# Local q, k and v projections: one whole float32 product in place of three products of parts

**Profiler page.** One profiled execution on the slowest core, in us unless ns is written; L12 is line 12 of the kernel. 1 busy time (PEld: TensorE's weight loads), 2 busy tenths in 40 slices (PEclk: granted clock), 3 DMA queues, 4 the chain that ended last, 5 costly groups with the idle time before them and its releaser, 6 DMA issues.

```text
span 425.7 us, 10302 instructions; the slowest of 8 cores (420.4 to 425.7 us)
## 1 busy us (share of the span) xinstructions
PE 398.3 (94%) x3726; PEld 276.9 (65%) x3726; DVE 322.7 (76%) x732; ACT 287.4 (68%) x573; POOL 185.0 (43%) x289
## 2 busy tenths in 40 slices
PE   7699987999998899999999989999999999999898
PEld 6444443456876676665545567776877777778687
DVE  4676998885318584888998979889889796976565
ACT  1315785776335368567578688798988888989642
POOL 6364681210101002214177759691949394662022
PEclk9757996999999999999999999999999999999999
DMA  6654320023000303022003043101010101010000
GB/s 145 138 126 131 87 64 16 3 50 133 2 0 2 77 0 80 7 77 67 17 3 78 3 107 108 40 2 39 2 40 2 38 4 38 2 39 15 3 12 26
DMA packets 26945, 19.42 MB, mean 46 GB/s; under 512 B 4208, under 2 KB 23664, under 8 KB 26896
## 3 DMA queue, kind: packets, MB, share of 16 engines
q1 hardware_dynamic: 24304, 17.59, 16.0%
q10 hardware_dynamic: 2592, 1.18, 1.1%
HBM read 8.60 MB, written 0.52 MB: 21 GB/s over the span
## 4 chain that ended last, share of the span: by engine, by line
PE 63%; DVE 15%; POOL 7%; issue 6%; ACT 5%; DMA 2%; SPq 1%; DVEq 0%; POOLq 0%; ACTq 0%
PE psum L85 17%; DVE attention_row_max L631 5%; PE psum L593 5%; PE psum L546 5%; PE psum L1919 4%; PE psum L1798 4%; PE psum L576 3%; POOL local_qk L1539 3%; PE psum L1297 3%; POOL local_rlength L1551 3%; PE psum L1318 3%; PE psum L1272 2%; PE psum L1219 2%; DVE local_terms L1363 2%; ACT local_prob_q L1491 2%
## 5 line engine op out<-in xcount | busy, mean ns | idle before, releaser
L631 DVE TENSOR_REDUCE attention_row_max<-psum 128x2 f32<-128x512 f32 x128 | 82.2, 684 | 20.1 <-PE psum L546 19.4
L675 ACT ACTIVATE attention_prob<-psum 128x512 f32<-128x512 f32 x128 | 72.5, 597 | 30.0 <-PE psum L576 26.6
L1539 POOL TENSOR_TENSOR local_qk<-local_terms 128x256 f32<-128x256 f32 x64 | 45.3, 728 | 28.9 <-DVE local_terms L1363 28.7
L1551 POOL TENSOR_TENSOR local_rlength<-local_length_held,base_minus_half 128x8 f32<-128x8 f32 x32 | 53.4, 1669 | 2.7
L1491 ACT ACTIVATE local_prob_q<-psum,local_bias,local_rlength 128x128 f32<-128x128 f32 x128 | 48.4, 463 | 4.7 <-DVE local_bias L1398 4.2
L85 PE MATMUL psum<-network_hid,network_h_parts 128*128 128x512 f32 x192 | 48.0, 400 | 1.6 <-DVE network_whole L976 1.6
L546 PE MATMUL psum<-attention_k_stack,attention_q_stack 64*128 64x256 bf16 x256 | 43.1, 293 | 6.0 <-DVE attention_row_max L631 2.8
L85 PE MATMUL psum<-local_w_qkv_parts,local_shifted_parts 128*128 128x512 f32 x144 | 45.8, 427 | 1.1 <-DVE local_shifted_parts L90 0.4
L576 PE MATMUL psum<-attention_q_stack,attention_k_stack 64*128 64x256 bf16 x256 | 40.5, 281 | 2.6 <-ACT attention_prob L675 2.1
L85 PEld LDWEIGHTS psum<-network_hid,network_h_parts 128*128 128x128 f32 x192 | 35.0, 188 | 10.8 <-DVE network_whole L976 2.0
L1363 DVE TENSOR_TENSOR local_terms<-psum,local_rotary 128x512 f32<-128x512 f32 x64 | 41.0, 682 | 1.3 <-ACT local_squares L1450 1.3
(11 more groups left out here) (223 smaller groups left out, 930.5 us busy)
## 6 DMA issues: line engine op xcount, KB each, us to landing
attention_q_stack<-attention_qk_part SPq DMA_DIRECT2D x48, 64.0 KB, 2.0
attention_k_stack<-attention_qk_part SPq DMA_DIRECT2D x30, 64.0 KB, 2.0
local_v_middle<-local_v SPq DMA_DIRECT2D x12, 132.0 KB, 2.3
local_w_qkv<-in_local_w_qkv SPq DMA_DIRECT2D x2, 768.0 KB, 6.7
attention_k_stack<-attention_qk_part ACTq DMA_DIRECT2D x18, 64.0 KB, 2.1
network_whole<-in_ffn_h SPq DMA_DIRECT2D x1, 1024.0 KB, 8.0
network_hid<-in_ffn_h SPq DMA_DIRECT2D x1, 1024.0 KB, 6.3
gated_w<-in_gated_w SPq DMA_DIRECT2D x2, 384.0 KB, 3.8
```

Source lines behind the costliest of these rows:

```text
L631: self.nc.vector.tensor_reduce(self.row_max[m % 2][:, :, 2 * u + e], self.scores_q[e], AX.X, ALU.max).then_inc(self.max_found, 1)
L675: self.nc.scalar.activation(self.prob[u % 4][:, e, :, :], self.scores_k[e], ACT.Exp, scale=float(HD) ** -0.5).then_inc(self.exp_done, 1)
L1539: nc.gpsimd.tensor_tensor(to[:, :, e, :], own[:, :, e, :], other[:, :, 1 - e, :], ALU.add).then_inc(self.added, 1)
L1551: nc.gpsimd.tensor_tensor(self.rlength[m % T_RING][:, use, :], self.length2_held[:, use, :], self.consts["minus_half"][:, 0:LHEADS], ALU.p ...
```

**Old kernel.**

| what | before |
|---|---|
| median of 3 runs | 426.91 us |
| the profiled execution's own time | 427.6 us |
| its span, slowest core | 425.7 us |
| spans of the 8 cores | 420.4 to 425.7 us |
| TensorE (PE) busy | 398.3 us, 94% |
| VectorE (DVE) busy | 322.7 us, 76% |
| ScalarE (ACT) busy | 287.4 us, 68% |
| GpSimd (POOL) busy | 185.0 us, 43% |
| the three products of parts of the local projections, PE | 45.8 us for 144 records |
| share of PE in the chain that ended last | 63% |

**Reference program.**

```python
def _layer(x, wqkv, qs, ksc, wo, lg, lb, w1, b1, w2, b2):   # x: batch x 256 x 128
    h = shift_token(x)            # features 64..127 are those of the token before, zero for the first
    qkv = h @ wqkv                # 128 x (3 * 512)
    q, k, v = jnp.split(qkv, 3, axis=-1)
    ...
    q = l2norm(q) * qs
    k = l2norm(k) * ksc
    q, k = rotary_xpos(q, k)
    o = local_attention(q, k, v)  # windows of 64 tokens, each sees itself and the one before
    x = x + o @ wo
    ...
```

**Change tried.** The weights of both layers are loaded whole into buffers of their own, and nothing of them is rounded or split. The shifted tokens are copied whole: ScalarE copies the unshifted half of the features, VectorE the shifted half. Each of the 48 projections is a single float32 matmul. The lists of orders lose the step of ScalarE that rounded the second layer's weights, and one such step of the first layer; they are otherwise the same. Its core:

```diff
-        self.w_qkv_parts = sb("w_qkv_parts", [P, 2, 3, INNER], F32R)
+        w_qkv_later = sb("w_qkv1", [P, 3, INNER])
...
-        self.shifted_parts = [sb(f"shifted_parts{i}", [P, 2, SEQ], F32R) for i in range(2)]
+        self.shifted = [sb(f"shifted{i}", [P, SEQ]) for i in range(2)]
...
     def load_qkv(self, sp, layer):
-
-        at_least(sp, self.weights_split, layer)
-        sp.dma_start(self.w_qkv[:, :, :], self.weights[layer]["w_qkv"]).then_inc(self.w_in, 16)
+        sp.dma_start(self.w_qkv[layer][:, :, :], self.weights[layer]["w_qkv"]).then_inc(self.w_in, 16)
...
                 if m == first:
-                    pe.wait_ge(self.weights_split, layer + 1)
+                    pe.wait_ge(self.w_in, 16 * (layer + 1))
...
-                pe.wait_ge(self.shifted_split, 2 * m + 2)
+                pe.wait_ge(self.shifted_low, m + 1)
+                pe.wait_ge(self.shifted_high, m + 1)
...
-            split_matmul(nc, self.qkv_ps[use % 2], lambda a: self.shifted_parts[m % 2][:, a, P * tile:P * tile + P],
-                         lambda b: self.w_qkv_parts[:, b, part, :], True, True).then_inc(self.qkv_done, 1)
+            nc.tensor.matmul(self.qkv_ps[use % 2], self.shifted[m % 2][:, P * tile:P * tile + P],
+                             self.w_qkv[layer][:, part, :], start=True, stop=True).then_inc(self.qkv_done, 1)
...
-        dve.wait_ge(self.weights_hi, layer + 1)
-        write_rest(nc, self.w_qkv_parts[:, 1], self.w_qkv[:, :, :], self.w_qkv_parts[:, 0]).then_inc(self.weights_split, 1)
         yield
...
-        def split_shifted(m):
-
-            x, parts = self.src[layer].of(m), self.shifted_parts[m % 2]
-            dve.wait_ge(self.shifted_hi, 2 * m + 2)
-            write_rest(nc, parts[0:HALF, 1, :], x[0:HALF, :], parts[0:HALF, 0, :]).then_inc(self.shifted_split, 1)
-            write_rest(nc, parts[HALF:P, 1, 1:SEQ], x[HALF:P, 0:SEQ - 1], parts[HALF:P, 0, 1:SEQ]).then_inc(self.shifted_split, 1)
+        def shift_high(m):
+            dve.wait_ge(*self.x_ready(m))
+            if m < 2:
+                dve.wait_ge(self.ready, m + 1)
+            at_least(dve, self.qkv_done, 6 * (m - 1))
+            nc.vector.tensor_copy(self.shifted[m % 2][HALF:P, 1:SEQ], self.src[layer].of(m)[HALF:P, 0:SEQ - 1]).then_inc(self.shifted_high, 1)
...
-            act.wait_ge(*self.parts_free)
-        act.wait_ge(self.w_in, 16 * (layer + 1))
-        at_least(act, self.qkv_done, 6 * BATCH * layer)
-        at_least(act, self.weights_split, layer)
-        nc.scalar.copy(self.w_qkv_parts[:, 0], self.w_qkv[:, :, :]).then_inc(self.weights_hi, 1)
-        yield
-
-        def round_shifted(m):
-            x = self.src[layer].of(m)
+            act.wait_ge(*self.region_free)
+
+        def copy_low(m):
             act.wait_ge(*self.x_ready(m))
-            if m < 2:
-                act.wait_ge(self.ready, m + 1)
             at_least(act, self.qkv_done, 6 * (m - 1))
-            parts = self.shifted_parts[m % 2]
-            nc.scalar.copy(parts[0:HALF, 0, :], x[0:HALF, :]).then_inc(self.shifted_hi, 1)
-            nc.scalar.copy(parts[HALF:P, 0, 1:SEQ], x[HALF:P, 0:SEQ - 1]).then_inc(self.shifted_hi, 1)
+            nc.scalar.copy(self.shifted[m % 2][0:HALF, :], self.src[layer].of(m)[0:HALF, :]).then_inc(self.shifted_low, 1)
```

More of the change, by code:

```diff
@@ L1085, in __init__ @@
         sb.end = max(sb.end, beyond)
-        self.w_qkv, self.rotary_plain = sb("w_qkv", [P, 3, INNER]), sb("rotary_plain", [P, 2, 2, 2, LHD])
+        self.w_qkv, self.rotary_plain = [sb("w_qkv0", [P, 3, INNER]), w_qkv_later], sb("rotary_plain", [P, 2, 2, 2, LHD])
         self.dim_scale = [sb(f"dim_scale{i}", [P, 2, LHD]) for i in range(2)]
@@ L1102, in __init__ @@
             "w_in", "wo_in", "tables_in", "ready", "tables_made", "rotary_made")
-        self.weights_hi, self.weights_split, self.shifted_hi, self.shifted_split = sems(
-            "weights_hi", "weights_split", "shifted_hi", "shifted_split")
+        self.shifted_low, self.shifted_high = sems("shifted_low", "shifted_high")
         self.qkv_done, self.turned, self.scored, self.prob_turned, self.pv_done, self.o_turned, self.out_done = sems(
@@ L1340, in prep_vector @@
             dve.wait_ge(*self.region_free)
-            for parts in self.shifted_parts:
-                nc.vector.memset(parts[HALF:P, :, 0:1].bitcast(F32), 0.0).then_inc(self.ready, 1)
+            for shifted in self.shifted:
+                nc.vector.memset(shifted[HALF:P, 0:1], 0.0).then_inc(self.ready, 1)
             yield
-        def split_shifted(m):
-            x, parts = self.src[layer].of(m), self.shifted_parts[m % 2]
-            dve.wait_ge(self.shifted_hi, 2 * m + 2)
-            write_rest(nc, parts[0:HALF, 1, :], x[0:HALF, :], parts[0:HALF, 0, :]).then_inc(self.shifted_split, 1)
-            write_rest(nc, parts[HALF:P, 1, 1:SEQ], x[HALF:P, 0:SEQ - 1], parts[HALF:P, 0, 1:SEQ]).then_inc(self.shifted_split, 1)
+        def shift_high(m):
[4 more added lines that the diff above has]
+            nc.vector.tensor_copy(self.shifted[m % 2][HALF:P, 1:SEQ], self.src[layer].of(m)[HALF:P, 0:SEQ - 1]).then_inc(self.shifted_high, 1)
         def take_qk(m, use):
@@ L1376, in prep_vector @@
         for m in self.batches(layer):
-            split_shifted(m)
+            shift_high(m)
             yield
@@ L1459, in prep_scalar @@
         for m in self.batches(layer):
-            round_shifted(m)
+            copy_low(m)
             yield
```

**Outcome.** New time over old: 1.0141, so slower.

The changed kernel took 433.2 us (median of 4, 433.06 to 433.62) against 426.97 us: a ratio of 1.0141, 95% interval 1.0106 to 1.0176. It is slower by 6.2 us, less than 2% but clear of the noise.

The account below looks back on a forecast made before the run. The prediction took PE to bound the kernel between 205 and 375 us, with DVE close behind only at first. Its terms, +3.1 - 1.2 - 2.5 = -0.6 us, gave 426.0 us, between 420.5 and 431.0.

Parts of the forecast that it names:

- What bounds the kernel: Between 205 and 375 us PE limits: time added there mostly lands in the end, time off DVE or ACT only in part.
- The price of the product: On PE, a whole 512-column product takes about 0.86 us against 0.80 us for three of parts: 48 x 0.06, +3.1 us.
- The give-back: Lighter copies and hand-overs: -1.2 us from three batches on tight DVE, -2.5 us from the dropped weight split and shorter hand-overs.
- The sum: Over the whole kernel: +3.1 - 1.2 - 2.5 = -0.6 us, so 426.0 us.
- The strongest slower case: On PE, 512-column float32 records cost half as much again: 21 us more, 447 us; slower by over 2% had chance 0.07.

**Why the prediction was wrong.**

It said 426.0 us, no change, within 420.5 to 431.0; the kernel took 433.2 us. The main cause of the measured slowdown is that the whole float32 product holds TensorE longer than three float32r products of parts, 0.86 us against 0.70 us in one place of the chain: with that product alone put into the kernel before, and every rounding and subtraction kept, the time was 433.67 us and the stretch from the first to the last projection grew from 165.8 to 172.1 us, by 6.3 us.

**What bounds the kernel: right.** It placed the limit on TensorE between 205 and 375 us and said that time added there mostly lands in the end while time taken from VectorE or ScalarE lands in part. The trace after has PE's share of the chain at 75%, from 63%, and VectorE and ScalarE each 6 us lighter without a gain to match.

**The price of the product: this step failed.** It compared 0.80 us for three products of parts with 0.86 us for the whole one and added 0.06 us for each of 48, 3.1 us. Both readings were right, but they came from different kinds of place. The 0.80 us was read behind matmuls of 64*64. A product leaves three records in the trace as parts and two as a whole, and in such a place the first of them is late: it is about 0.10 us longer, and so is the whole product. The 0.86 us was worked out from a row without that delay (8 records of 256 columns had taken 1.73 us). In one and the same place the two forms are 0.16 us apart: 0.80 and 0.96 us where the first record is late, 0.70 and 0.86 us on the chain where it is not, 1.42 and 1.72 us for two products in a row. Of 36 products with no idle time of TensorE beside them, 28 to 30 took 0.15 to 0.17 us more in each core, counted from the record in front to the record behind. So the estimate of the whole product by its columns held; what was taken too long, by the 0.10 us of a late first record, was the product of parts that it replaces. 48 x 0.16 us are 7.7 us in place of the 3.1; 6.3 us of them reached the end of the stretch with the product changed alone, twice the 3.1.

The Trainium skill, page "FP8 and Floating Point Precision", section TensorE Precision Notes, has "True FP32: 4 passes through PE array". An estimate from that page's figure, 4 x 512 columns at 2.4 GHz, is 0.853 us. The trace agrees: the product without a late first record took 0.86 us, in a stretch with a granted clock of 1.00; the 0.10 us of a late first record come on top.

**The give-back: right in kind, sized at twice its worth.** It counted 3.7 us for the lighter hand-over: 1.2 us for three batches while VectorE is tight and 2.5 us for the weights' split and the shorter hand-overs after 250 us. With the hand-over alone the stretch shrank by 1.7 us, from 165.8 to 164.1. In the eight cores, 0.6 to 0.8 us of it had come in by the projection at about 250 us and 0.9 to 1.0 us came in after that. A hand-over of a microsecond pays only where TensorE stands waiting for it, and mostly it does not. The hand-over of the first batch of the second layer, before the change (timeline, start, length, engine):

```profile
292.10 0.41 PE L1783 MATMUL psum<-base_ident,gated_shifted 128*128 128x128 f32 x2 [0.26 <-DMA gated_shifted<-local_x1T]
292.65 0.42 ACT L1444 CAST local_shifted_parts<-local_x1T 64x256 fp32r<-64x256 f32 x1
293.10 0.40 ACT L1445 CAST local_shifted_parts<-local_x1T 64x255 fp32r<-64x255 f32 x1
293.54 0.87 DVE L90 TENSOR_TENSOR local_shifted_parts<-local_x1T,local_shifted_parts 64x256 fp32r<-64x256 f32 x2 [0.21 <-ACT local_shifted_parts L1445]
...
294.66 0.47 PE L85 MATMUL psum<-local_w_qkv_parts,local_shifted_parts 128*128 128x512 f32 x1
```

and with the change:

```profile
296.55 0.41 PE L1769 MATMUL psum<-base_ident,gated_shifted 128*128 128x128 f32 x2 [0.23 <-DMA gated_shifted<-local_x1T]
...
296.84 0.40 ACT L1431 COPY local_shifted<-local_x1T 64x256 f32<-64x256 f32 x1
...
297.81 0.29 DVE L1346 COPY local_shifted<-local_x1T 64x255 f32<-64x255 f32 x1
...
299.11 0.59 PE L1194 MATMUL psum<-local_w_qkv,local_shifted 128*128 128x512 f32 x1
```

The tokens lie ready 2.31 us after the transposes of the first line in the one case (294.41) and 1.55 us in the other (298.10), but the projection starts 2.56 us after them in both: TensorE has other matmuls ahead of it in its order. The 0.76 us saved there buy next to nothing; with the hand-over changed alone, this projection was ahead of the kernel before by no more than the projection at 250 us was.

**The sum.** 3.1 - 3.7 was to be -0.6 us. Measured apart, 6.3 - 1.7 = +4.6 us; together, +4.1 us in the stretch of every core. The 0.5 us between are not settled; the hand-over was measured with ScalarE's rounding of the weights kept, 2 x 1.48 us, which the change drops.

**The rest of the 6.2 us.** The slowest core moved by 1 to 2 us more than the stretch, in instructions that both kernels share. Cores of one execution reached the network's first product anywhere from 76.8 to 86.0 us, and the kernel before measured against itself moved its slowest core between 424.5 and 427.9 us. In the mean of all cores the change costs 4.4 and 5.0 us in its two measurements. I read the rest as chance, which the means support and do not prove.

**The range and the rival.** The strongest slower case, that a record of 512 columns costs half as much again as its columns say (447 us), did not occur: going from 256 to 512 columns made a record 592 - 379 = 213 ns longer, and it held TensorE for 0.43 us where one of 256 columns holds it for 0.22 us. What was missing was the plain middle case, that the products of parts are cheaper than the one place showed: 0.10 us each, 48 x 0.10 = 4.8 us.

**What to carry to other kernels.**

Three float32r products of parts held TensorE for 0.70 us for 512 columns and a whole float32 product for 0.86 us, and either for 0.10 us more where its first record came late. On a kernel whose TensorE hardly rests, the splitting on other engines (12 us of VectorE's and ScalarE's work here, net of the copies) was nearly free, and giving it up returned 1.7 us. When two forms of an operation are compared by tenths of a microsecond and one runs 48 times, take both in the same kind of place, and from the start of the matmul in front to the start of the one behind: a record's own start lay up to 0.08 us before the matmul in front of it was done. A run of the same form many times in a row is a check; the network's products of parts, which stand one behind another in both kernels, start 0.23 us apart. A saving off the bounding engine is worth what that engine waits for it, so look for the wait before counting it.

**What the runs showed of the hardware.**

- A whole float32 matmul leaves two records for each product, of 592 ns at 512 columns and 379 ns at 256, and holds TensorE 0.43 us a record at 512 columns behind float32 matmuls of 128*128 without a pause; in 29 of 48 places the first record is 697 ns, and what follows is 0.10 us late.
- Three float32r products of 512 columns hold TensorE 0.70 us, 0.23 us each, and 0.80 us where the first record is late. The first record can be stamped 0.03 us after the start of the last 128*128 float32 record in front, which holds TensorE for 0.11 us; the time from the product's own start to the next start is then 0.78 us, 0.08 us too much.
- VectorE copies 64 x 255 float32 from SBUF in 0.29 us, where the subtraction of two tensors of that size took 0.41 us. The Trainium skill, page "VectorE: DVE Perf Modes", section "The perf-mode tier table (the rule you actually need)", gives an fp32 `tensor_copy` in SBUF twice the rate and an fp32 `tensor_tensor` none; the trace agrees, and writing float32r took the same 0.29 us.
- Within one execution of one program the cores came to the same instruction up to 9 us apart (76.8 to 86.0 us), with a mean granted clock from 60 to 85 us of 0.93 and 0.80.
